# One more edge column of four chunks fetched row by row, by ScalarE

## The edit

ScalarE fetches one more column of each of the chunks 1 to 4, row by row, in portions of one register load of four numbers and four row DMAs. SyncE's column moves one place to the left, and GpSimd gathers one column less in each of these chunks. While ScalarE is in chunk c it issues rows for chunk c+1: one portion after each root and each square of a mixer tile from step 2 on, one after each GELU from step 2 on, four ahead of `copy_pieces(c)`, five ahead of `edge_exps(c)`, and all that are left of the 32 portions after the chunk's last step.

```diff
-ROW_COLS = (1, 1, 1, 1, 1, 0)
+SYNC_COLS = (1, 1, 1, 1, 1, 0)
+ACT_COLS = (0, 1, 1, 1, 1, 0)
+ROW_COLS = [a + b for a, b in zip(SYNC_COLS, ACT_COLS)]
+ACT_LOADS = 4
...
-                for n in range(ROW_COLS[c]):
+                for n in range(SYNC_COLS[c]):
...
-            def square_tile(t):
+            def square_tile(t, c):
                 if t >= 1:
                     kv_root(t - 1)
+                    fetch_for(c + 1, 1)
...
                 sc.activation(sq[:, t % 2, :], bank[t % 2][0:P, :], ACT.Square).then_inc(sq_ready, 1)
+                fetch_for(c + 1, 1)
...
+            act_regs = [act.alloc_register(f"act_row{k}") for k in range(ACT_LOADS)]
+            fetched = [0]
+
+            def fetch_for(c, batches):
+
+                if c >= C or ACT_COLS[c] == 0:
+                    return
+                if fetched[0] == 0:
+                    if c == 1:
+                        act.wait_ge(row_i_in, 16 * ROW_AT[C])
+                        act.wait_ge(zu_stored, PART_INC * G)
+                        act.wait_ge(hot_used, HCH)
+                    else:
+                        act.wait_ge(state_stored[c - 2], 16)
+                u, col = ROW_AT[c] + SYNC_COLS[c], SIZES[c] - ACT_COLS[c]
+                for p in range(fetched[0], min(fetched[0] + batches * ACT_LOADS, Q), ACT_LOADS):
+                    act.load(act_regs, row_i[u:u + 1, p:p + ACT_LOADS])
+                    for k in range(ACT_LOADS):
+                        r = act.snap(act_regs[k], min_val=0, max_val=N - 1)
+                        act.dma_start(slot[c % 2][p + k:p + k + 1, col, 0:KR], zu_dram[bass.ds(r, 1), :]).then_inc(row_in[c], 16)
+                    fetched[0] += ACT_LOADS
...
                 for _ in range(GELUS[c][step]):
                     gelu_block(gelus[0])
                     gelus[0] += 1
+                    if step >= 2:
+                        fetch_for(c + 1, 1)
...
             for c in range(C):
+                fetched[0] = 0
                 for step in range(STEP_FILL, STEP_PRODUCT):
                     act_background(c, step)
+                fetch_for(c + 1, 4)
                 copy_pieces(c)
...
+                fetch_for(c + 1, 5)
                 edge_exps(c)
...
                 for step in range(STEP_MAX, STEPS):
                     act_background(c, step)
+                fetch_for(c + 1, Q // ACT_LOADS)
```

More of the change, by code:

```diff
@@ L529, in _ @@
                     store_states(c - 1)
-                    if c + 1 < C and ROW_COLS[c + 1]:
+                    if c + 1 < C and SYNC_COLS[c + 1]:
                         sp.wait_ge(state_stored[c - 1], 16)
@@ L779, in act_background @@
                     if u < T:
-                        square_tile(u)
+                        square_tile(u, c if step >= 2 else C)
                     elif u == T:
@@ L785, in act_background @@
                     gelus[0] += 1
+                    if step >= 2:
+                        fetch_for(c + 1, 1)
             for t in range(KV_FIRST):
-                square_tile(t)
+                square_tile(t, C)
             for c in range(C):
+                fetched[0] = 0
                 for step in range(STEP_FILL, STEP_PRODUCT):
                     act_background(c, step)
+                fetch_for(c + 1, 4)
                 copy_pieces(c)
```

## What the kernel has to compute

```python
src, dst = (edge_index[0], edge_index[1])
ZU = jnp.einsum('nd,kdr->knr', Z, U)
zs = ZU[:, src, :]
zd = ZU[:, dst, :]
logits = (zs * zd).sum(-1) / scale
seg_max = jax.vmap(lambda l: jax.ops.segment_max(l, dst, num_segments=N))(logits)
exp_l = jnp.exp(logits - seg_max[:, dst])
seg_sum = jax.vmap(lambda e: jax.ops.segment_sum(e, dst, num_segments=N))(exp_l)
alpha = exp_l / (seg_sum[:, dst] + 1e-16)
weighted = alpha[..., None] * zs
agg = jax.vmap(lambda w_: jax.ops.segment_sum(w_, dst, num_segments=N))(weighted)
```

## Baseline

| | |
|---|---|
| time, median of 3 runs | 887.64 us (886.86 to 893.62) |
| profiled execution: its own time, its span | 885.5 us, 883.5 us |
| busy in the span: DVE, POOL, PE, ACT | 68%, 64%, 60%, 26% |
| gathers of GpSimd, L592 | 411, busy 388.6 us, idle between them ("issue") 125.3 us |
| VectorE at the product, L1497, waiting for the gathers | 57.4 us in 4 waits, the longest 40.3 us |
| single rows by SyncE, L504 | 640 |
| share of the chain that ended last: POOL, issue, DVE | 53%, 22%, 12% |

### Its profile

How to read it: one execution, slowest core, us unless ns; L and a number is a source line. 1 busy time by engine, 2 the same in 40 slices (tenths; PEclk the granted TensorE clock), 3 DMA queues, 4 the chain that set the end, 5 groups by cost and what they waited for, 6 DMA issues and landing times.

```text
span 883.5 us, 11149 instructions
## 1 busy us (share of the span) xinstructions
PE 532.0 (60%) x2493; PEld 369.5 (42%) x2494; DVE 602.8 (68%) x1607; ACT 234.0 (26%) x522; POOL 562.2 (64%) x600
## 2 busy tenths in 40 slices
PE   8476740882864596736730267803696498888840
PEld 8466720331432344323420134602475376666630
DVE  6999960398997895859920898895478733333327
ACT  3206000215113210131000300511398143343324
POOL 1277777777777777777777777732730167777740
PEclk9755555766685555555555576866695599999985
DMA  7598100411441135114411324121165033323249
GB/s 175 159 351 279 28 25 26 153 28 27 152 168 27 28 117 203 28 28 152 167 28 26 114 59 167 27 108 44 31 187 208 13 90 95 95 92 99 96 136 352
DMA packets 47869, 96.85 MB, mean 110 GB/s; under 512 B 18600, under 2 KB 32121, under 8 KB 46410
## 3 DMA queue, kind: packets, MB, share of 16 engines
q1 hardware_dynamic: 23846, 65.55, 20.3%
q0 software_dynamic: 20224, 29.08, 13.2%
q10 hardware_dynamic: 3748, 1.70, 0.8%
HBM read 52.71 MB, written 44.52 MB: 110 GB/s over the span
## 4 chain that ended last, share of the span: by engine, by line
POOL 53%; issue 22%; DVE 12%; PE 6%; DMA 4%; ACT 2%; POOLq 0%; SPq 0%; DVEq 0%
POOL edge_buf L592 41%; POOL expert_rows L656 5%; POOL xn_grad L644 3%; POOL zd_rows L607 3%; DVE edge_buf L1527 2%; PE bank L1108 1%; PE bank L1151 1%; DMA xn_grad<-xn_table,in_row 1%; DVE stats L1216 1%; DVE acc L1786 1%; DVE acc L1783 1%; PE bank L1072 1%; PE bank L922 1%; DVE xn_grad L1240 1%; DVE bank L1501 1%
## 5 line engine op out<-in xcount | busy, mean ns | idle before, releaser
L592 POOL DMA_INDIRECT edge_buf<-zu_table,src_i x411 | 388.6, 946 | 125.3 <-issue 125.3
L1007 PE MATMUL bank<-wkv,xT 128*125 128x512 f32 x100 | 78.7, 931 | 80.4 <-DVE hbuf L1386 55.0
L644 POOL DMA_INDIRECT xn_grad<-xn_table,in_row x56 | 54.6, 975 | 69.7 <-DVE out_row L1734 52.4
L1050 PE MATMUL bank<-w_sb,hbuf 128*125 128x256 f32 x100 | 43.9, 583 | 86.0 <-DVE acc L1403 86.0
L1747 DVE TENSOR_TENSOR zd_buf<-bank,hbuf 128x256 f32<-128x256 f32 x56 | 23.8, 424 | 76.6 <-PE bank L1185 76.6
L1527 DVE TENSOR_TENSOR_SCAN edge_buf<-bank,s_last,edge_buf 128x84 f32<-128x84 f32 (+1 forms) x272 | 74.3, 353 | 0.0
L1497 DVE TENSOR_TENSOR zd_buf<-bank,edge_buf 128x512 f32<-128x512 f32 (+1 forms) x54 | 33.6, 666 | 59.3 <-DMA edge_buf<-zu_table,src_i 57.4
L1454 DVE TENSOR_TENSOR_SCAN zd_buf<-bank,z_last,zd_buf 128x84 f32<-128x84 f32 (+1 forms) x256 | 73.3, 365 | 0.0
L656 POOL DMA_INDIRECT expert_rows<-zd_buf,out_row x56 | 56.9, 1015 | 22.2 <-issue 14.9
L1007 PEld LDWEIGHTS bank<-wkv,xT 128*125 128x125 f32 x100 | 24.9, 275 | 104.1 <-DVE hbuf L1386 56.3
L1050 PEld LDWEIGHTS bank<-w_sb,hbuf 128*125 128x125 f32 x100 | 25.9, 282 | 95.6 <-DVE acc L1403 88.9
(11 more groups left out here) (386 smaller groups left out, 1127.5 us busy)
## 6 DMA issues: line engine op xcount, KB each, us to landing
zd_rows<-hbuf SPq DMA_DIRECT2D x1, 13312.0 KB, 47.5
edge_states<-edge_buf SPq DMA_DIRECT2D x4, 3024.0 KB, 9.8
zd_buf<-zd_rows SPq DMA_DIRECT2D x4, 2688.0 KB, 9.6
edge_buf<-zu_table SPq DMA_DIRECT2D x640, 0.2 KB
edge_buf<-zu_table,src_i POOLq DMA_INDIRECT x411, 2.4
edge_buf<-expert_rows SPq DMA_DIRECT2D x4, 1280.0 KB, 9.7
acc<-in_x SPq DMA_DIRECT2D x5, 560.0 KB
xn_table<-edge_buf SPq DMA_DIRECT2D x5, 560.0 KB
```

What stands on the lines that cost most here:

```text
L592: gp.indirect_dma_start(out=slot[c % 2][:, j, 0:KR], out_offset=None, in_=zu_dram, in_offset=bass.IndirectOffsetOnAxis(ap=src_i[:, AT[c] + ...
L644: gp.indirect_dma_start(out=x_ring[:, u % RING, :], out_offset=None, in_=xn2_dram, in_offset=bass.IndirectOffsetOnAxis(ap=in_row[:, u:u + ...
L1007: mm(bank[t % 2][0:P, :], xT[:, c, t * P:(t + 1) * P], wkv[:, c, :], start=c == 0, stop=False)
L1050: mm(y_psum, hT[:, g % 2, m, u * P:(u + 1) * P], w2_sb[:, m, :], start=m == 0, stop=False)
```

## Measured

| | before | after |
|---|---|---|
| time, median | 887.70 us (886.86 to 893.62, 4 runs) | 965.70 us (962.61 to 966.32, 4 runs) |
| span of the profiled execution | 883.5 us | 960.9 us |
| gathers of GpSimd | 411, mean 946 ns | 407, mean 946 ns |
| share of the chain that ended last: GpSimd, ScalarE's queue | 53%, - | 8%, 21% |

What follows compares the result with a forecast made beforehand. GpSimd's gathers were taken to bound the kernel before; with ScalarE's portions, chunk 3's product starts 15 us late and chunk 4's 43 us later than 557.06, not made up afterwards: 930 us against 887.70, range 898 to 955.

Steps and rivals of the forecast that it cites:

- GpSimd's gathers bound the kernel, and four fewer are worth 5.0 us: VectorE's products of chunks 3 and 4 wait for the last gather; four columns less could start chunk 4 near 552.
- A portion costs about 2.7 us on ScalarE: One load and four row issues on ScalarE, estimated from SyncE at up to 2.95 us; 32 portions make 86 us a chunk.
- The way to a faster kernel, a load hidden behind the issues: Rival: a ScalarE portion costs only four issues, 1.7 us; 5 us are saved, 882.6 us; chance of faster 0.07.
- Five portions ahead of the exponentials make VectorE 5 us late in each of the chunks 1 to 3: Ahead of ScalarE's exponentials: 13.5 us of portions against roughly 8 us of room, 5 us late per chunk.
- The rows left behind the last GELU, over 50 us, delay chunk 3 by 15 us and chunk 4 by 43 us: Chunks 2 and 3: 19 portions left after the last GELU, 51 us; products of chunks 3 and 4 start 15 and 43 us late.
- The last GELU of chunk 2, the start of that sum, was put 5 us late: On ScalarE in chunk 2: the last GELU, ending at 421.9 us before, was taken to end 5 us later.
- The range: Whole kernel, 898 to 955 us: chunk 4 some 9 us late at 2.0 us a portion, some 60 at 2.95.
- the 40 us of room ahead of chunk 3: VectorE's wait of 40.30 us before chunk 3's product; the prediction still had that product start 15 us late.

## Afterwards

### Why the prediction was right in direction and too small in size

**The cause.** ScalarE pays for every row in its own program: 2.44 us for a portion of one register load and four row issues, 32 portions or about 80 us for each of the four columns. Its copies, exponentials and roots, for which VectorE waits, stand behind these portions. With each column fetched by one DMA of as many bytes instead (of rows 0 to 127, not the ones that are needed), the kernel took 881.9 us against 965.7: the bytes, the waits for a free slot and the 407 gathers cost nothing, and the loss is the issuing.

**GpSimd's gathers bound the kernel, and four fewer are worth 5.0 us: right.** With one DMA for a column the time fell from 886.7 to 881.9 us, 4.8 us (ratio 0.9943, 0.9923 to 0.9963).

**A portion costs about 2.7 us on ScalarE: right, a little high.** It was estimated from SyncE's rows, where a load brings 16 numbers. Measured are 2.44 us for a portion between others, and 53.37 us for 20 portions, 2.67 each, in a stretch in which a 3 MB store runs for part of the time. The way to a faster kernel, a load hidden behind the issues, did not come about: the load of four adds 0.84 us. With 16 numbers to a load, 24 loads fewer in each column, the kernel took 919.0 us.

The Trainium skill, in "DMA: Bandwidth & Descriptors", section "Issuing engines are not separate DMA queues", states that starting DMAs from several engines saves only the time that a sequencer needs to start them, which is usually small beside the DMA. The trace agrees that this time is what is at stake, but here it was not small: 80 rows of 0.2 KB, with their register loads, took 51.66 us of ScalarE, where one DMA for a whole column of 128 rows took 0.34 us to issue.

**Five portions ahead of the exponentials make VectorE 5 us late in each of the chunks 1 to 3: right in chunks 2 and 3, too small in chunk 1, and left out in chunk 0.** VectorE waited 4.27 and 4.50 us for the exponentials of chunks 2 and 3, instead of 0.19 each. In chunks 0 and 1 a sixth portion, behind a mixer tile's square, stands ahead of the exponentials, and a mixer tile's root behind them; VectorE waited 10.05 and 10.16 us for that root, instead of 2.05 each.

**The rows left behind the last GELU, over 50 us, delay chunk 3 by 15 us and chunk 4 by 43 us: right as far as it went.** With ScalarE fetching for chunks 3 and 4 alone, chunk 3 started 15.6 us late, chunk 4 39.6 us late, and the time was 926.2 us, near the 930 forecast for all four columns. That these sizes are so near is in part luck. The last GELU of chunk 2 ended 9.2 us late there and not 5, because the four portions ahead of chunk 2's copies, put at nothing, made its product 5.7 us late; the 20 portions behind that GELU, at 52.5 us instead of 54, and the four ahead of chunk 3's copies, at 9.3 instead of 11, gave 3.2 us back.

**The step that failed: the last GELU of chunk 2, the start of that sum, was put 5 us late.** It ended at 464.7 us instead of 421.9, 42.8 us late. The account began in chunk 2: what ScalarE's rows do to chunk 0 was put at nothing, the 5 us of chunk 1 were not carried on, and the four portions ahead of chunk 2's copies were put at nothing as well, none of it with a reason. In chunks 0 and 1 ScalarE's idle time is shorter than the rows put there (6.5 us ahead of the first copy before, against 11.80 us of rows), and the waits for the gathers leave VectorE little room, as its rows in the kernel before show (products of chunks 0, 1 and 2, and the same three reciprocals behind a root):

```profile
201.08 7.05 DVE L1497 TENSOR_TENSOR zd_buf<-bank,edge_buf 128x512 f32<-128x512 f32 x11 [0.54 <-ACT bank L746]
...
220.06 0.25 DVE L1383 RECIPROCAL ss<-ss 125x16 f32<-125x16 f32 x1 [2.05 <-ACT ss L751]
...
256.47 0.22 DVE L1383 RECIPROCAL ss<-ss 125x16 f32<-125x16 f32 x1
...
280.45 7.05 DVE L1497 TENSOR_TENSOR zd_buf<-bank,edge_buf 128x512 f32<-128x512 f32 x11 [5.02 <-DMA edge_buf<-zu_table,src_i]
...
299.72 0.25 DVE L1383 RECIPROCAL ss<-ss 125x16 f32<-125x16 f32 x1 [2.05 <-ACT ss L751]
...
384.25 7.05 DVE L1497 TENSOR_TENSOR zd_buf<-bank,edge_buf 128x512 f32<-128x512 f32 x11 [9.95 <-DMA edge_buf<-zu_table,src_i]
```

In the changed kernel the same instructions start at 206.52, 233.58, 282.07, 306.47, 333.86 and 424.60 us. The delay up to chunk 2's product is made like this:

| where | VectorE's delay there, us | added |
|---|---|---|
| chunk 0, product: 20 rows in a block ahead of the copies, for which VectorE had already waited 0.54 us before | 5.4 | 5.4 |
| chunk 0, root behind the exponentials: portions ahead of both | 13.5 | 8.1 |
| chunk 1, while the target rows are filled: 24 rows ahead of a root, VectorE waits 12.02 us | 25.6 | 12.1 |
| chunk 1, product | 26.0 | 0.4 |
| chunk 1, root behind the exponentials: as in chunk 0 | 34.1 | 8.1 |
| chunk 2, product: 16 rows ahead of the copies | 40.4 | 6.2 |

From there the delay grows by 4.1 at chunk 2's exponentials, 5.5 at chunk 3's product, 4.3 at its exponentials and 19.4 at chunk 4's product: 73.6 us, where the prediction had 43. The span is longer by 77.4; the last 3.8 come after chunk 4 began and were not traced to one cause (eight runs of the kernel before lie up to 8 us apart).

The range had a slip of its own: at its dearest portion, 2.95 us, the prediction has chunk 4 some 60 us late, which makes 948 us, and its upper end was 955; the 965.7 measured lie beyond both.

**Why the 40 us of room ahead of chunk 3 do not take this up.** They do, when ScalarE fetches for chunks 1 and 2 alone: chunk 2 then started 31 us late and chunk 3 2.2 us early, and the time rose by only 7.6 us, by the trace through SyncE, which stored chunk 2's states 31 us later and so sent out the load of chunk 4's target rows 31 us later; VectorE waited 12.06 us for it. With all four columns ScalarE's 80 rows start behind the last GELU of chunk 2, whenever that is, so the lateness is passed on and the rows use up the room. The parts do not add: 7.6 and 39.5 us alone, 78.0 together.

### What to carry to other kernels

Fetching single rows costs the issuing engine its own time, here 2.44 us for four rows, and everything behind them in its program waits; an engine that is 26% busy may be idle for too short a time at the places where the rows are put. Cost such a change by walking through that engine's program from the first place where an issue is put, not from the place where the largest block stands, and carry the lateness on; room at a later wait can be used once. Look also at what the delayed results release on other engines: here SyncE's load of target rows went out 31 us later, because it stood behind a store that had been delayed by as much.

### What the runs showed of the hardware that was not expected

ScalarE's issues were slower while a large store of another queue ran. SyncE issued the store of chunk 2's states, 3 MB, at 471.91 us in the changed kernel. ScalarE's row issues in two stretches of 9.8 us, while it ran (DMA engines 86% busy) and after it (15%), count, then min/median/max in ns:

```profile
L800 ACTq DMA_DIRECT2D edge_buf<-zu_table x9: 235/824/1243, 472.3 to 481.7; - x9
...
L800 ACTq DMA_DIRECT2D edge_buf<-zu_table x16: 234/234/511, 481.7 to 490.6; - x16
```

Nine rows instead of 16 went out. The stretch agrees with the store, and the same was seen with 16 numbers to a load (12 rows in the 10 us of the store, 21 in the next 10). Around the store of chunk 0's states, issued at 263.72 us, 24 rows took 18.02 us, where 24 rows from 215.81 on took 14.06. Busy DMA engines alone seem not to be enough: from 224.0 to 229.7 us, in a load of target rows by SyncE that was issued at 223.54, they were 97% busy, and ScalarE's 11 rows there took 234 ns in the median and 467 at most (in another such load, issued at 338.50, one of 12 rows took 915). That the store is the cause was not tested apart.

A load of four numbers into ScalarE's registers adds 0.84 us. One of 16, read at one place, with issues at 450.37, 452.10 and 452.74 us around it, adds 452.74 - 450.37 - 2 x 0.40 = 1.57 us. The loads' own records have a median of 0.59 us for four numbers and 1.27 us for 16: four times the numbers for about twice the time.
